# A straight program for a four-layer graph network, with its outer stages run in two halves

## The chip, the cores and the metric

The kernel runs on one core of one Trainium2 chip. A core has five engines that each follow their own instruction stream and meet only through semaphores: TensorE (PE, matmuls, with its weight loads shown as PEld), VectorE (DVE), ScalarE (ACT), GpSimd (POOL) and SyncE (SP, here only a queue that starts DMAs). The metric is the device time of one launch in microseconds; lower is better.

## The reference, cut to what matters

The input is `x` (16 graphs, 512 nodes, 64 features) and one 512 x 512 matrix `adj`. Four layers follow one another, each with a residual and a layer norm over the 64 features:

```python
x = _layernorm(x + _L0_gnn_ref(x, 0, L0_gnn_net_params, adj), axis=-1)
x = _layernorm(x + _L1_gnn_ref(x, adj, L1_gnn_Wh, ...), axis=-1)
x = _layernorm(x + _L2_gnn_ref(x, adj, adj, L2_gnn_weight, L2_gnn_bias), axis=-1)
x = _layernorm(x + _L3_gnn_ref(x, adj, L3_gnn_weight_self, ...), axis=-1)
```

- Layer 0: twice `z = relu((adj @ z) @ W)`.
- Layer 1: graph attention. For each of 8 heads and each graph, `h = x @ W`, scores `h h^T * adj` (zeros masked), a row softmax, and the softmax times `h`; the heads are joined, pass a leaky ReLU, and a ninth attention of the same form gives 64 features.
- Layer 2: `x`, `adj x` and `adj adj x` (each `adj` power counted twice, as both supports are `adj`) times parts of one weight, plus a bias. It is done as two products with `adj` in a row.
- Layer 3: `x @ W_self + (adj @ x) @ W_nb + bias`.

## The kernel before, in words

**Layout.** `X` holds all 512 nodes of all graphs: 4 row blocks `i` of 128 nodes in the partitions, 1024 columns (16 graphs x 64 features). Column half `c` = 0 is graphs 0 to 7, `c` = 1 graphs 8 to 15. Everything else lies in one large buffer, `arena`, whose parts are used again from stage to stage, and in the 8 banks of PSUM (`PS`).

**Outer stages.** A projection stage (`p_stage(s)`, s = 0 to 3) goes over 8 pairs of graphs: PE turns a pair's columns (L919), ACT copies them to `XT` (L519), PE multiplies by the stage's 128 x 128 block-diagonal weights (L932; 1 product for s = 0 and 1, 3 for s = 2, 2 for s = 3), ACT takes the high f16 half (L529) and DVE the low one (L697). A stage of products with `adj` (`a_stage(a)`, a = 0 to 4) makes for each row block `i` and each column half `c` one block of 12 matmuls of 128 x 512 (L951: high x high, high x low, low x high). Each block goes to one of two banks and is taken out by ACT (L553, L560) or DVE (L850, L866). The order on PE is p0, a0, p1, a1, attention, p2, a2, a3, p3, a4, each over all 16 graphs.

**Norms.** A norm (`norm_rows` on DVE, `whole_rows` on POOL, `spread` on ACT) goes over 5 pieces, three of 128 x 1024 and two of 128 x 512: sum of the row (L706), minus the mean (POOL L410, or DVE L711 for the two half pieces), square (ACT L544), sum of squares (DVE L717, L719), square root (ACT L546), reciprocal and one Newton step (DVE L722 to L732 or POOL L416 to L422), and the scaling of the row into `X` (POOL L424 or DVE L735). The next stage starts when `X` is written. While a norm runs, PE gives out matmuls whose results nobody reads (`keep_clock`, L964: 44, 68 and 32 of them).

**Attention.** It runs in steps. A unit is two heads of one graph; it has 4 steps (128 rows each), so 64 units of the 8 heads and 8 units of the ninth attention (two graphs each, "the out phase") give 288 steps. The table `LAG` gives each operation a time in steps after its own unit or row block began; in each step an engine issues the operations whose whole part of the lag falls there, in the order of the fraction. PE per unit: `left` (L995 to L997), `scores` (L1026, L1036) four times, `turn` (L1053) twice, `times_values` (L1071, L1080), `head_out` (L1092), `add_h2` (L1102); in the out phase `rows` (L1111, L1112) and `rows_out` (L1120). ACT: `exps` (L579), `cat_small` (L608), copies. DVE: `scale_max` (L784), `recip` (L795), `cat` (L815), `left_low` (L757), `keep_low` (L822), copies. POOL: `norm` (L464), `negate` (L458), `halves_2` (L474, L477), and once a graph `double` (L444, L446) and `values`. SP sends two of four row blocks of the softmax through a DMA transpose (`send`, L313).

The function `attention` writes out the first two graphs (32 steps), then a hardware loop (`loop`, L85) of 7 iterations of 32 steps, then the drain and the out phase. PE also has loops in `a_stage` and `keep_clock`.

## Time and profile before

| | us |
|---|---|
| median of 3 runs | 1194.95 (1193.62 to 1195.28) |
| the profiled execution | 1193.24 |
| its span, first to last instruction | 1191.4 |
| start to the first matmul of attention | 102.56 |
| attention, to its last matmul | 102.56 to 1035.4 |
| after attention | 1035.4 to 1191.4 |

How to read it: 1.84 us of the profiled execution lie outside the span. Stages are told apart by the times at which PE's lines change. "Idle before" is the time an engine stood still ahead of an instruction, with the one that let it go.

### The profile page before, as it was taken

How to read it: one execution, taken by the hardware profiler on the slowest of the kernel's cores; microseconds unless marked ns; L12 is line 12 of the kernel's file. 1: busy time of each engine (PE TensorE's matmuls, PEld its weight loads, DVE VectorE, ACT ScalarE, POOL GpSimd, SP SyncE). 2: the span in 40 equal slices, each digit the busy share in tenths (PEclk: the TensorE clock that was granted, in tenths of full speed). 3: DMA queues.
4: the chain of work that ended last, by engine and by line, in shares of the span. 5: the costliest groups of instructions: out<-in, count | busy, mean ns of one | idle time of the engine just before them, and what ended most of it. 6: DMA issues, size and time to landing. Idle time of an engine off the chain costs nothing.

```text
span 1191.4 us, 30733 instructions
## 1 busy us (share of the span) xinstructions
PE 1058.0 (89%) x10360; PEld 581.1 (49%) x10360; DVE 933.9 (78%) x2205; ACT 811.3 (68%) x1810; POOL 885.9 (74%) x1251
## 2 busy tenths in 40 slices
PE   6996899998999899898899989989999988789994
PEld 5552444454444454454454544544445555576471
DVE  6156788987888888788888889878888888474757
ACT  4343688887888788787877878878888877332131
POOL 2034888888888888788888888888888888633525
PEclk9998899999999999999999999999999999899997
DMA  6000434446335444334434443453354533100003
GB/s 146 1 1 15 100 82 92 97 81 104 85 81 98 90 96 92 81 80 104 85 80 101 78 99 90 87 100 82 87 99 75 90 81 81 36 1 1 1 1 70
DMA packets 343620, 87.87 MB, mean 74 GB/s; under 512 B 341968, under 2 KB 342992, under 8 KB 343504
## 3 DMA queue, kind: packets, MB, share of 16 engines
q1 hardware_dynamic: 343504, 86.16, 35.7%
q8 instruction: 92, 1.51, 0.6%
q14 instruction: 24, 0.20, 0.1%
HBM read 4.33 MB, written 2.10 MB: 5 GB/s over the span
## 4 chain that ended last, share of the span: by engine, by line
PE 32%; POOL 18%; DVE 17%; issue 17%; ACT 14%; DMA 1%; DVEq 0%; POOLq 0%; ACTq 0%; SPq 0%
POOL arena L464 9%; ACT arena L579 8%; PE PS L1071 6%; PE PS L951 5%; PE PS L1036 5%; DVE arena L784 4%; PE PS L932 4%; PE PS L1080 4%; PE PS L1026 3%; PE PS L1053 3%; DVE arena L803 2%; ACT arena L601 2%; POOL arena L477 2%; POOL negm L458 2%; PE PS L1102 2%
## 5 line engine op out<-in xcount | busy, mean ns | idle before, releaser
L464 POOL TENSOR_SCALAR arena<-arena,rinv 128x512 f32<-128x512 f32 x576 | 418.1, 726 | 88.0 <-DVE rinv L795 46.3
L579 ACT ACTIVATE arena<-arena,negm 128x512 f32<-128x512 f32 x576 | 409.4, 714 | 61.9 <-POOL negm L458 59.0
L784 DVE CUSTOM_DVE_ANT_0 arena<-PS,ADJX 128x512 f32<-128x512 f32 x576 | 370.7, 681 | 4.3 <-PE PS L1036 3.2
L1036 PE MATMUL PS<-arena 64*128 64x512 f16 x1728 | 238.2, 380 | 0.0
L1026 PE MATMUL PS<-MASK,IM 64*128 64x512 bf16 x1152 | 176.1, 382 | 38.5 <-DVE mx L784 28.5
L477 POOL TENSOR_TENSOR arena<-arena 128x512 f16<-128x512 f32 x144 | 163.7, 1157 | 9.4
L1071 PE MATMUL PS<-arena 128*64 128x256 f32 x1152 | 149.5, 404 | 11.7 <-issue 7.4
L1036 PEld LDWEIGHTS PS<-arena 64*128 64x128 f16 x1728 | 89.4, 95 | 99.8 <-issue 3.6
L608 ACT ACTIVATE arena<-PS,bhS 128x512 f32<-128x512 f32 x128 | 80.9, 683 | 75.1 <-PE PS L1092 75.1
L458 POOL TENSOR_TENSOR negm<-zero,mx 128x2 f32<-128x2 f32 x288 | 101.5, 352 | 33.7 <-DVE mx L784 10.8
L1053 PEld LDWEIGHTS PS<-ident,arena 64*128 64x128 f32 x2304 | 83.9, 138 | 83.8 <-issue 83.8
L1071 PEld LDWEIGHTS PS<-arena 128*64 128x64 f32 x1152 | 81.9, 143 | 75.7 <-issue 47.3
L1053 PE MATMUL PS<-ident,arena 64*128 64x64 f32 x2304 | 102.7, 229 | 12.9 <-POOL arena L464 12.8
L764 DVE TENSOR_TENSOR arena<-arena 128x1024 f16<-128x1024 f32 x72 | 109.9, 1526 | 1.2 <-ACT arena L588 0.8
L579 ACT ACTIVATION_READ_ACCUMULATOR arena<-arena,negm 128x1 f32 x576 | 110.0, 191 | 0.0
L795 DVE RECIPROCAL rinv<-rsum 128x2 f32<-128x2 f32 x288 | 46.4, 161 | 79.0 <-ACT arena L579 42.9
L1080 PE MATMUL PS<-arena 128*64 128x256 f16 x1728 | 108.0, 274 | 0.0
L803 DVE COPY arena<-PS 128x512 f32<-128x512 f32 x144 | 98.0, 681 | 9.4 <-PE PS L1053 9.4
L1080 PEld LDWEIGHTS PS<-arena 128*64 128x64 f16 x1728 | 97.3, 111 | 13.0 <-issue 1.6
L951 PE MATMUL PS<-arena,ATh 128*128 128x512 f16 x320 | 95.2, 379 | 3.3 <-ACT arena L560 1.2
L1026 PEld LDWEIGHTS PS<-MASK,IM 64*128 64x128 bf16 x1152 | 43.9, 96 | 96.7 <-DVE mx L784 65.1
L815 DVE SCALAR_TENSOR_TENSOR arena<-PS,bhP,arena 128x512 f32<-128x512 f32 x128 | 89.9, 744 | 0.0
(129 smaller groups left out, 1520.0 us busy)
## 6 DMA issues: line engine op xcount, KB each, us to landing
arena<-arena SPq DMA_TRANSPOSE x320, 2.7
X<-in_x_dram SPq DMA_DIRECT2D x8, 256.0 KB, 5.0
out_dram<-X SPq DMA_DIRECT2D x3, 512.0 KB, 3.8
arena<-in_adj_dram SPq DMA_DIRECT2D x1, 1024.0 KB, 5.6
arena<-in_L_gnn_Wh_dram SPq DMA_DIRECT2D x2, 256.0 KB, 3.7
out_dram<-X SPq DMA_DIRECT2D x2, 256.0 KB, 2.6
arena<-in_L_gnn_W_out_dram SPq DMA_DIRECT2D x1, 256.0 KB, 3.6
arena<-in_L_gnn_weight_dram SPq DMA_DIRECT2D x2, 80.0 KB, 3.5
```

Source lines behind the costliest of these rows:

```text
L458: pool.tensor_tensor(negm[:, r, :], zero[:, :], mx[:, r, :], ALU.subtract).then_inc(S["s_neg"], 1)
L464: last = pool.tensor_scalar(E[:, r, e, :], E[:, r, e, :], rinv[:, r, e:e + 1], P_SCALE, ALU.mult, ALU.mult)
L477: last = pool.tensor_tensor(P16[:, u % 2, 1, 1, e, :], E[:, r, e, :], P16[:, u % 2, 1, 0, e, :], ALU.subtract)
L579: last = act.activation(E[:, r, e, :], E[:, r, e, :], ACT.Exp, bias=negm[:, r, e:e + 1], accum_out=rsum[:, r, e:e + 1])
L784: dve.tensor_tensor_reduce(out=E[:, r, e, :], in0=scores_of(l)[e], in1=ADJX[:, l % NB, :], scale=1.0, scalar=-3.0e38, op0=ALU.mult, op1=AL ...
L803: dve.tensor_copy(probs(u, i, 1), turned(1)).then_inc(S["p_high"], 1)
L951: last = pe.matmul(PS[:, c, :], left[:, j, bass.ds(P * i, P)], right[:, q, j, halfc(c)], start=(k == 0), stop=(k == 3 * NB - 1))
L1026: pe.matmul(bS[e], IM[r, F - F * h:F - F * h + P], MASK[r, i, h, :], start=(h == 0), stop=False, tile_position=(F * e, 0))
L1036: last = pe.matmul(bS[e], left_part[r, u % 2, block], right, start=False, stop=(way == 2), tile_position=(F * e, 0))
L1053: last = pe.transpose(turned(h)[:, j, e, :], E[rows, r, e, P * j:P * j + P], ident[rows, rows], tile_position=(F * h, 0))
L1071: pe.matmul(columns[HALF_ROWS[e], 1], v, PT[:, u % 2, e, j], start=(j == 0), stop=(j == NB - 1), tile_position=(0, F * e))
L1080: last = pe.matmul(columns[HALF_ROWS[e], 0], v, PT16[:, u % 2, part_p, e, j], start=(j == 0 and way == 0), stop=(j == NB - 1 and way == 2) ...
```

## The change

**No loops.** `loop` is gone; attention and the `adj` stages are written out for all iterations, and so are all waits.

**Halves.** Projection, `adj` product and norm are now functions of a half `c`, and the halves are set in turn by hand. The unit of a norm is a piece (row block, half) of 128 x 512. A set `FAST` names the 12 pieces (of 32) that DVE centres and scales itself; POOL does the others. `keep_clock` is gone. The norm of layer 0 for half 1 moves into the attention's first steps (`later_...`), the norm of layer 1 for half 0 into its out phase (`early_...`).

**Weights centred.** For layers 2 and 3 the weights (with the identity added for the residual) and the biases have their mean over the 64 outputs taken off once, at the start. So the last two norms have no row sum and no centring; DVE takes the block out of PSUM straight into `CEN` (`ln_in`). The biases are added by DVE when the pairs are taken out, no more by POOL.

**Loads.** SP now loads the layer 0 weights and the first half of `x` first, then `adj`, then the other half of `x`, then the rest. The buffers have new places in `arena`. `LAG` has new numbers; where they change an order is shown below.

```diff
-    "left": 1.8, "scores": 4.2, "turn": 7.8, "times_values": 12.65, "add_h2": 14.75,
-    "head_out": 13.7, "rows": 12.15,
+    "left": 1.85, "scores": 4.05, "turn": 8.0, "times_values": 12.35, "add_h2": 14.8,
+    "head_out": 13.3, "rows": 11.0,
...
+FAST = {(0, 0, 1), (0, 0, 3), (0, 1, 0), (0, 1, 1), (0, 1, 2), (0, 1, 3), (1, 0, 2), (1, 0, 3), (1, 1, 1), (1, 1, 3),
+        (3, 1, 2), (3, 1, 3)}
...
-            for it in loop(eng, 1, B // 2):
+            for it in range(1, B // 2):
...
+            def norm_half(ln, c):
+
+                ln_in(ln, c, 0)
+                ln_var(ln, c, 0)
+                ln_in(ln, c, 1)
+                ln_inverse(ln, c, 0)
...
+                ln_in(ln, c, 3)
+                ln_inverse(ln, c, 2)
+                ln_var(ln, c, 3)
+                ln_inverse(ln, c, 3)
...
+            def later_root(at, u):
+                if at.heads and isinstance(at.it, int) and at.it == 0 and 1 <= u <= NB:
+                    ln_root(0, 1, u - 1)
...
+            def early_root(at, u):
+                if u in (4, 5):
+                    ln_root(1, 0, 2 * (u - 4))
+                    ln_root(1, 0, 2 * (u - 4) + 1)
...
+            def a_rows(a, c, i):
...
+            pe.wait_ge(S["bd_net"], 4)
+            turn_pair(0, 0)
+            p_half(0, 0)
+            turn_pair(0, 4)
             pe.wait_ge(S["ld_adj"], 16)
...
+            p_half(0, 1)
+            pe.wait_ge(S["at_lo"], NB)
+            for i in range(NB):
+                a_rows(0, 0, i)
...
+            a_rows(0, 1, 0)
+            a_rows(0, 1, 1)
+            turn_pair(1, 0)
+            a_rows(0, 1, 2)
+            a_rows(0, 1, 3)
...
+            p_half(1, 0)
+            a_rows(1, 0, 0)
+            a_rows(1, 0, 1)
+            turn_pair(1, 4)
+            a_rows(1, 0, 2)
+            a_rows(1, 0, 3)
+            p_half(1, 1)
+            for i in range(NB):
+                a_rows(1, 1, i)
...
-            keep_clock(44)
...
-            keep_clock(68)
-            p_stage(2)
-            a_stage(2, projected(2))
-            a_stage(3, lambda c, j: pe.wait_ge(S["q1_lo"], j + 1) if c == 0 else None)
-
-            keep_clock(32)
-            p_stage(3)
-            a_stage(4, projected(3))
+            turn_pair(2, 0)
+            pe.wait_ge(S["g2"], PAIRS)
+            pe.wait_ge(S["u_lo"], UNITS)
+            p_half(2, 0)
+            for i in range(NB):
+                a_rows(2, 0, i)
+            turn_pair(2, 4)
+            p_half(2, 1)
+            for i in range(NB):
+                a_rows(3, 0, i)
+            for i in range(NB):
+                a_rows(2, 1, i)
+            turn_pair(3, 0)
+            p_half(3, 0)
+            for i in range(NB):
+                a_rows(3, 1, i)
+            for i in range(NB):
+                a_rows(4, 0, i)
+            turn_pair(3, 4)
+            p_half(3, 1)
+            for i in range(NB):
+                a_rows(4, 1, i)
```

The order on PE at the end of attention, before (the last `rows_out`, `keep_clock` as a loop, then turns L919 and products L932 of the first pairs):

```order
L1120 MATMUL PS<-IS,arena 128x128 x4
L85 UNCONDITIONAL_BRANCH
L964 MATMUL PS<-MASK,identb 128x512 x4
L85 REGISTER_ALU
L85 COMPARE_AND_BRANCH
L919 MATMUL PS<-ident,X 128x128 x8
L932 MATMUL PS<-BD,arena 128x128 x12
```

and in the changed kernel (L1328 `rows_out`, L1107 turns, L1112 products, L1143 the `adj` blocks):

```order
L1328 MATMUL PS<-IS,arena 128x128 x4
L1107 MATMUL PS<-ident,X 128x128 x8
L1112 MATMUL PS<-BD,arena 128x128 x12
L1107 MATMUL PS<-ident,X 128x128 x4
L1112 MATMUL PS<-BD,arena 128x128 x12
L1107 MATMUL PS<-ident,X 128x128 x4
L1112 MATMUL PS<-BD,arena 128x128 x24
L1143 MATMUL PS<-arena,ATh 128x512 x2
```

The keeping matmuls are gone, and the `adj` blocks come after four pairs, where eight came first.

The order on PE in the out phase, before, from the last of the 16 matmuls of `rows` to the next `times_values` (L1071, L1080):

```order
L1112 MATMUL PS<-IE,arena 128x64
L1026 MATMUL PS<-MASK,IM 128x512 x4
L1036 MATMUL PS<-arena 128x512 x6
L1071 MATMUL PS<-arena 64x2x128 x8
L1080 MATMUL PS<-arena 64x2x128 x24
```

and in the changed kernel (L1320 `rows`, L1234 and L1244 `scores`, L1279 and L1288 `times_values`):

```order
L1320 MATMUL PS<-IE,arena 128x64
L1234 MATMUL PS<-MASK,IM 128x512 x4
L1244 MATMUL PS<-arena 128x512 x6
L1234 MATMUL PS<-MASK,IM 128x512 x4
L1244 MATMUL PS<-arena 128x512 x6
L1279 MATMUL PS<-arena 64x2x128 x8
L1288 MATMUL PS<-arena 64x2x128 x24
```

A second row block's scores now stand between `rows` and the product that needs them.

The order on ACT within a unit of the heads, before (L601 `u_high`, L596 `probs_low`, L608 `cat_small`, L579 `exps`, L572 `left_high`, L588 `high_0`):

```order
L601 ACTIVATE arena<-PS 128x512
L596 ACTIVATE arena<-PS 128x4x2x64
L608 ACTIVATE arena<-PS,bhS 128x512 x2
L579 ACTIVATE arena,rsum<-arena,negm 128x512 x2
L572 ACTIVATE arena<-PS 128x512
L579 ACTIVATE arena,rsum<-arena,negm 128x512 x2
```

and in the changed kernel, in one of the first units, which carries a square (L574) and ends in a square root (L578) of the moved norm (L662 `u_high`, L657 `probs_low`, L640 `exps`, L669 `cat_small`, L633 `left_high`, L649 `high_0`):

```order
L662 ACTIVATE arena<-PS 128x512
L657 ACTIVATE arena<-PS 128x4x2x64
L574 ACTIVATE arena<-arena 128x512
L640 ACTIVATE arena,rsum<-arena,negm 128x512 x2
L669 ACTIVATE arena<-PS,bhS 128x512 x2
L633 ACTIVATE arena<-PS 128x512
L640 ACTIVATE arena,rsum<-arena,negm 128x512 x2
L657 ACTIVATE arena<-PS 128x4x2x64
L640 ACTIVATE arena,rsum<-arena,negm 128x512 x2
L649 ACTIVATE arena<-arena 128x1024
L578 ACT_TABLE_LOAD
L578 ACTIVATE arena<-arena 128x8
```

`cat_small` now follows one pair of exponentials, and a table load stands before the square root (another stands before the next exponential). Over the whole program ACT has 14 table loads in place of 4. PE's order within the heads' units is as before; on DVE `left_low` and `keep_low` each moved ahead of a `scale_max`.

## Rows read from the trace of the kernel before

**Rows 1.** The page: busy time by engine, and the chain by engine.
```profile
PE 1058.0 (89%) x10360; PEld 581.1 (49%) x10360; DVE 933.9 (78%) x2205; ACT 811.3 (68%) x1810; POOL 885.9 (74%) x1251
PE 32%; POOL 18%; DVE 17%; issue 17%; ACT 14%; DMA 1%; DVEq 0%; POOLq 0%; ACTq 0%; SPq 0%
```
**Rows 2.** Busy time by stage: stretch, its length, busy us of each engine, clock, DMA.
```profile
0.00:31.35 31.35, 19.97 (x137) 18.53 (x138) 20.68 (x35) 13.81 (x24) 8.27 (x23) 1.00 0.65 139
31.35:52.30 20.95, 20.88 (x98) 9.27 (x95) 0.94 (x2) 4.81 (x9) 0.00 (x0) 1.00 0.00 0
52.30:64.80 12.50, 11.43 (x97) 10.97 (x98) 4.69 (x7) 8.76 (x16) 0.00 (x0) 1.00 0.01 2
...
86.80:102.56 15.76, 9.64 (x46) 4.21 (x44) 13.07 (x25) 3.52 (x9) 10.20 (x14) 0.94 0.08 17
102.56:128.90 26.34, 19.89 (x131) 7.63 (x131) 15.18 (x43) 16.11 (x36) 13.18 (x22) 0.71 0.18 40
128.90:227.60 98.70, 91.73 (x1002) 47.46 (x1000) 84.95 (x218) 79.63 (x183) 87.34 (x126) 1.00 0.42 92
227.60:834.90 607.30, 556.00 (x6004) 288.50 (x6002) 519.46 (x1309) 488.80 (x1118) 524.74 (x757) 0.99 0.44 90
834.90:933.50 98.60, 93.32 (x1021) 47.96 (x1019) 86.48 (x221) 82.06 (x187) 86.48 (x125) 1.00 0.50 89
933.50:1035.40 101.90, 83.07 (x971) 54.29 (x972) 72.48 (x171) 67.16 (x153) 81.19 (x105) 0.95 0.36 74
1035.40:1052.70 17.30, 14.67 (x68) 6.44 (x67) 13.43 (x16) 4.84 (x7) 13.56 (x17) 1.00 0.00 0
1052.70:1081.00 28.30, 26.99 (x225) 26.55 (x226) 19.41 (x39) 9.79 (x20) 3.13 (x5) 0.94 0.01 1
...
1134.50:1154.20 19.70, 19.68 (x161) 19.33 (x162) 11.27 (x21) 8.40 (x16) 0.00 (x0) 0.91 0.00 1
...
1175.90:1191.40 15.50, 0.00 (x0) 0.00 (x0) 11.08 (x22) 2.21 (x6) 5.40 (x8) 0.61 0.48 109
```
**Rows 3.** The loop's line L85 on PE's queue: all, and the first of attention (min/median/max ns).
```profile
L85 PEldq COMPARE_BRANCH  x58: 76/215/3737, 37.9 to 1172.0; - x58
...
L85 PEldq COMPARE_BRANCH  x1: 3362/3362/3362, 286.9 to 286.9; - x1
```
**Rows 4.** PE in order of time around that branch: start, us, operation, idle before.
```profile
285.57 1.08 PE L1102 MATMUL PS<-arena,WO 128*64 128x512 f32 x4 [0.66 <-DVE arena L822]
...
290.49 0.61 PE L1026 MATMUL PS<-MASK,IM 64*128 64x512 bf16 x4 [2.12 <-DVE mx L784]
```
**Rows 5.** Busy time by engine over one graph of the loop.
```profile
317.40:366.70 49.30, 45.69 (x502) 23.71 (x500) 43.14 (x110) 40.51 (x94) 43.71 (x64) 1.00 0.42 92
```
**Rows 6.** ACT in order of time, `cat_small` of one unit.
```profile
348.45 1.27 ACT L608 ACTIVATE arena<-PS,bhS 128x512 f32<-128x512 f32 x2 [1.24 <-PE PS L1092]
```
**Rows 7.** PE in order of time, out phase.
```profile
961.55 1.95 PE L1071 MATMUL PS<-arena 128*64 128x256 f32 x16 [1.38 <-issue]
```
**Rows 8.** Line L546, square roots of the norms on ACT, ns.
```profile
L546 ACT ACT_TABLE_LOAD  x2: 1283/1283/1283, 76.8 to 1041.7; - x2
```
**Rows 9.** Costs by shape, 1035 to 1192: busy us, mean ns.
```profile
L706 DVE TENSOR_REDUCE arena<-arena 128x8 f32<-128x512 f32 x6 | 4.0, 666 | 0.1
L711 DVE TENSOR_TENSOR arena<-arena 128x512 f32<-128x512 f32 x6 | 4.2, 708 | 0.2
L424 POOL TENSOR_TENSOR X<-arena 128x1024 f32<-128x1024 f32 x9 | 17.1, 1901 | 0.7
```
**Rows 10.** PE in order of time, two pairs of projection stage 2.
```profile
1069.36 2.84 PE L932 MATMUL PS<-BD,arena 128*128 128x128 f32 x24
...
1072.48 2.84 PE L932 MATMUL PS<-BD,arena 128*128 128x128 f32 x24
```
**Rows 11.** SP, the loads of `x`; and the page's DMA issues, a half-row store.
```profile
8.60 8.83 SPq L291 DMA_DIRECT2D X<-in_x_dram  x8
out_dram<-X SPq DMA_DIRECT2D x2, 256.0 KB, 2.6
```
**Rows 12.** The page: a DMA queue, its packets, MB and share of 16 engines.
```profile
q8 instruction: 92, 1.51, 0.6%
```

More of the change, by code:

```diff
@@ L80 @@
 UNIT_STEPS = NB * UNITS
-def loop(eng, first, end):
-    with eng.Fori(first, end) as i:
-        yield i
 def build(nc, x, adj, net, wh, bh, w_out, b_out, w2, b2, w_self, w_nb, b3, out):
@@ L655, in _ @@
+            for p in range(4, PAIRS):
+                low_q(0, p)
             dve.wait_ge(S["ld_adj"], 16)
@@ L985, in _ @@
             pe.wait_ge(S["masked"], 4)
-            keep_clock(44)
+            pe.wait_ge(S["q_done"], 2 * PAIRS)
             AV_AHEAD = before("times_values", "left")
+            assert before("rows", "left") == AV_AHEAD and LAG["rows"] < LAG["times_values"]
             def left(at, u):
```

817 lines of the change are left out of this document (489 added, 328 removed).

## The prediction, made before the changed kernel was run

> **What bounds the kernel now.** I read the page first: PE is busy 89% of the span, but the chain that ended last leans on all engines, a third on PE and 17% each on DVE and on issue [rows 1]. So no engine's total decides, and the stages have to be read one by one; for that I took busy time by stage [rows 2]. Its rows show four kinds of time. The `adj` stages are PE alone (20.95 us for 96 matmuls at full clock, 2.6 us for a block of 12). Around the norms PE has nothing of use: 86.80 to 102.56, 1035.40 to 1052.70 (its 14.67 us are `keep_clock`), and the last 15.50 us with no matmul at all. The heads go by at 98.70 us per 32 steps (two graphs) when written out (128.90 to 227.60) and 98.60 in the last pass, but 607.30 / 6 = 101.2 in between. The out phase with the drain takes 101.90 us with PE at 83.07. Then the views of single places: the branch line, PE in order of time around it, one graph of the loop, ACT's and PE's idle places [rows 3 to 7].
>
> **Loops.** PE's branch back takes 3.36 to 3.74 us in attention [rows 3]; behind it the next scores start 2.12 us late [rows 4], and PE's clock is at the lower of its two levels for a few us (0.99 over the stretch, [rows 2]). It happens 6 times: 607.30 - 6 x 98.65 = **-15.4 us**. The written-out stretch of the same work is the direct measure, so I give it 13 to 17. The Trainium skill (Runtime: NRT & Kernel Launch, Instruction fetch mechanics) says that a taken branch out of the window forces a fetch, and the trace agrees with its 3.4 us.
>
> **Before attention.** `x`'s first half is issued behind 2 loads rather than 12: SP took 8.83 us for 8 parts, 1.1 each, from 8.60 on [rows 11]; now from about 2 to 6.5 us, landing about 11. PE then has the pairs of half 0 (12.50 us for 8, so some 6), the turns of `adj` (3.7) and half 1 (5.4): the first block at 26 instead of 31.35 [rows 2]. From there PE has two `adj` stages (41.9), 8 pairs (10.7), the 4 us of weight turns and products that stood at the start under the loads, two hand-overs of 1.4 (the last pair's low half: one ACT and one DVE operation), and 5 us in p_half(1, 1), where DVE has sums, centrings and inverses of the first norm between the low halves. That is 26 + 65 = 91, less the two turns issued early, 89.5. The first norm's half 0 (about 17 us of DVE work) fits beside, so attention starts there: 89.5 - 102.56 = **-13** (-8 to -18, as the DVE work costs 0 or twice what I say). The filling stretch of 26.34 us ran at clock 0.71 after PE had idled; now PE comes from matmuls: **-2** (0 to -5).
>
> **Layer 0's norm, half 1, inside the heads.** All four pieces are in `FAST`: per piece DVE has 3 x 0.71 and 2 x 0.67 [rows 9], and about 1.2 of small operations, 4.7 in all, 19 us. DVE is idle (49.30 - 43.14) / 4 = 1.5 us a unit [rows 5], spread over 7 units 11 us. ACT gets a square (0.6), a root (0.2) and two table loads of 1.28 [rows 8] in each of 4 units, 3.4, against 2.2 of idle [rows 5]. Summed: 8 us that DVE cannot hide, 3 to 5 of ACT, partly at the same time: **+11** (0, if the slow filling steps swallow it, to +20, if each is served alone). ACT's loads are the part I trust least. The Trainium skill (ScalarE: Activation LUTs, What ACT_TABLE_LOAD costs) states 2.66 us for every switch, with a drain. The trace has 1.28, so the measurement decides; 10 more loads would by the skill be 13.8 us dearer, 1138 in place of 1125 if none hides.
>
> **Order within the heads.** One graph takes 49.30 with PE at 45.69 [rows 5], so 3.6 us is all that an order can give. `add_h2` waits 0.66 once a graph for `keep_low` [rows 4], which moves ahead of two operations: gone. ACT stands idle 1.24 for `head_out` ahead of `cat_small` [rows 6] while the next exponential is ready; now that goes first, and rows reach POOL sooner. What stays is PE's own wait for `scale_max`, since PE's order is the same. I take -0.7 a graph on 16 graphs: **-11**. Ends: the 3.6 cannot go whole, -25; `cat_small` now comes up to 1.4 later and `add_h2` waits for it, +8.
>
> **Out phase.** `times_values` waits 1.38 after `rows` [rows 7], for two ACT copies and `rows_low`. One more row block of scores (1.1 us) now lies between. 8 units x 1.2 = -9.6; `early_...` adds 12 us of DVE and 7 of POOL, but from step 31 of 32, in the drain where both idle: +1. **-9** (-2, if POOL with 81.19 of 101.90 is next, to -14).
>
> **After attention.** PE has 24 blocks x 2.6 = 62.3, 8 pairs of stage 2 at 3.12 [rows 10] = 25.0, 8 of stage 3 at 19.70 / 8 less the start = 2.2 [rows 2] = 17.8: 105. Work of the other half now covers the norms. What is late is each hand-over: a block's last result goes through `again` or a norm before ACT, in order, copies the next pair, and a last pair's low half before the block. I count p(2,0) to block 2.1, block to p(2,1) 2, to p(3,0) 2, to p(3,1) 3, p(3,1) to block 1.5, and 2 for DVE, which has three copies a pair and the norm of layer 1 in p(2,0): 12.5. One us for `take_out` first. At the end a piece of 512: out of PSUM 0.7, square 0.6, sum 0.9, root 0.2, the inverse with scaling 1.5, behind another piece's 1.0, store 2.6 [rows 11]: 7.5. Sum 126 against 1191.4 - 1035.4 = 156: **-30** (-22 with hand-overs of double size, -36 with half). Of this, the centred weights take 4 POOL passes of 1.9 [rows 9] and more out of each norm; they matter in the tail alone, where 15.50 shrinks to 7.5.
>
> **Sum.** -15.4 - 13 - 2 + 11 - 11 - 9 - 30 = -69.4. From the profiled 1193.24 (1.84 us outside the span, kept) that is 1123.8. The median of the runs shown is 1.7 higher, 1194.95, so I say **1125**. The terms with all ends good sum to 1193 - 17 - 18 - 5 - 25 - 14 - 36 = 1078, all bad to 1193 - 13 - 8 + 20 + 8 - 2 - 22 = 1176; they are separate causes, so the forecast's own range is 1108 to 1142.
>
> **Rivals.**
> 1. *The order pays more.* If the exponential ahead of `cat_small` keeps POOL and DVE in front, PE's idle in a graph falls from 3.6 to 1.6 and 16 graphs give -32 rather than -11; 1104. For it: 1.24 us idle on ACT in each unit. Against: PE's waits for `scale_max` are of PE's own order.
> 2. *Halves trade one wait for another.* Hand-overs of 4 to 5 us each (five after attention, three before: +16), and the table loads stop ACT so that the in-order queues hold PE in each of the five places (+10): 1151. For it: each engine is an in-order queue, and DVE has 17 us of norm to weave into p_half(1, 1). Against: between the handed-over parts lie 10.4 us blocks.
> 3. *The straight stream stalls (slower).* Before, 92 packets on the instruction queue [rows 12] served a body that repeats. If a straight PE stream of 2000 matmul and load records per 98.7 us is not fetched ahead, each stop costs what the branch does, 3.6 us. From 3 such stops in each of 7 passes the gain of 70 is eaten (75.6); with 4 it is 1125 + 101 = 1226. Against: two written-out stretches at 98.6 and 98.7. The Trainium skill (same page and section) puts a block at 256 instructions and calls its crossing mostly hidden; by its figure unhidden blocks would be 8 a pass, 1327.
> 4. *The moved norm and new order cancel the loop gain in the heads* (no -15, e.g. as `LAG` fits worse): 1140; inside the range.
>
> **Chances.** Forecast 0.58, rival 1 0.17, rival 2 0.16, rival 4 0.07, rival 3 0.02. The range for 8 in 10 is 1100 to 1150: it takes in rival 1's centre, rival 4 and half of rival 2. About 0.2%, 2.4 us, is what a measurement can tell from no change. Faster by more 0.97, within 0.01, slower 0.02.
>
> **What would show it.** The profile after should have PE's first attention matmul (`left`) at 85 to 94; no branch rows of over 1 us and no stretch of the heads above 99 per 32 steps once the moved norm is past; the first 32 steps after filling slower by some 11 us than the next; units of the out phase at 12.5 in place of 13.7; 14 table loads at 1.28; PE's last matmul some 7.5 us ahead of the end; about 118 us from the last `rows_out` to PE's last matmul. It would be wrong if PE's gaps lie at instructions that wait for nothing in the heads (rival 3), if the gaps between halves pass 4 us (rival 2), or if a graph takes under 48 us (rival 1).

## The result, and the profile after

The changed kernel takes 1168.48 us, median of 4 (1165.15 to 1170.03), against 1195.12 (1193.62 to 1198.36) for the kernel before on the same chip: ratio 0.9777, 95% interval 0.9762 to 0.9792. It is faster, by 27 us where I forecast 70; 1168 lies outside my range of 1100 to 1150. The profiled execution took 1165.15, its span 1163.4, which is 28.0 less than the 1191.4 before. The page of the changed kernel, the lines that answer to [rows 1] and [rows 12], and two groups that come back below (columns: line, engine, operation, count | busy us, mean ns | idle before, releaser):

```profile
span 1163.4 us, 29101 instructions
PE 1019.5 (88%) x10216; PEld 562.6 (48%) x10216; DVE 943.8 (81%) x2275; ACT 824.9 (71%) x1848; POOL 860.8 (74%) x1271
...
q8 instruction: 82, 1.34, 0.5%
...
PE 34%; DVE 22%; POOL 20%; issue 11%; ACT 11%; SPq 1%; DVEq 0%; DMA 0%; ACTq 0%; POOLq 0%
...
L640 ACT ACTIVATE arena<-arena,negm 128x512 f32<-128x512 f32 x576 | 409.2, 713 | 154.5 <-POOL negm L480 152.1
...
L1234 PE MATMUL PS<-MASK,IM 64*128 64x512 bf16 x1152 | 175.1, 382 | 34.7 <-DVE mx L945 33.2
```

"issue" fell from 17% of the chain to 11%, and DVE rose from 17% to 22%, POOL from 18% to 20%: with the loops gone, more of the chain is waits between engines. I count a unit from its first `times_values` matmul (unit 0 to 71) and cut both executions there. Busy time by stage of the changed kernel (stretch, length, PE, PEld, DVE, ACT, POOL, clock, DMA share, GB/s), the rows that answer to [rows 2]:

```profile
25.35:87.15 61.80, 55.89 (x315) 32.38 (x312) 34.13 (x73) 23.70 (x45) 13.64 (x20) 1.00 0.03 6
87.15:114.00 26.85, 16.21 (x134) 7.02 (x133) 21.50 (x55) 17.76 (x41) 13.43 (x21) 0.87 0.18 40
114.00:223.60 109.60, 93.59 (x1002) 48.82 (x1000) 97.25 (x250) 92.33 (x197) 89.48 (x127) 0.98 0.44 83
223.60:820.10 596.50, 552.45 (x6003) 284.75 (x6001) 524.30 (x1311) 485.21 (x1117) 526.43 (x757) 0.99 0.42 92
820.10:919.10 99.00, 93.25 (x1021) 47.81 (x1020) 87.81 (x218) 82.21 (x191) 86.56 (x125) 1.00 0.41 89
919.10:1029.76 110.66, 81.80 (x962) 53.23 (x963) 83.80 (x202) 72.76 (x161) 91.78 (x120) 0.94 0.33 68
```

The kernel before, cut at the same events, the out phase ending at its last `rows_out` (1034.27 in its trace; its unit 64 began at 934.20):

| stretch | before | after | change | forecast |
|---|---|---|---|---|
| to the first `left` | 102.56 | 87.15 | -15.4 | -13 |
| filling | 26.34 | 26.85 | +0.5 | -2 |
| units 0 to 8 | 98.7 | 109.6 | +10.9 | +11 less a share of the order |
| units 8 to 56 | 607.3 | 596.5 | -10.8 | -15.4 - 8.4 |
| units 56 to 64 | 99.3 | 99.0 | -0.3 | a share of the order |
| units 64 to last `rows_out` | 100.1 | 110.7 | +10.6 | -9 |
| from there to the end | 157.1 | 133.6 | -23.5 | -30 |

A second execution of the changed kernel (r_after, below) took 593.9 us in units 8 to 56, -13.4 where the table has -10.8, and 111.0 in units 0 to 8:

```profile
223.50:817.40 593.90, 549.53 (x6000) 284.98 (x6000) 524.18 (x1309) 484.44 (x1116) 526.77 (x757) 1.00 0.42 92
```

Its twelve graphs there (four units each) take 49.26 to 49.75 us; in the first execution two take 50.9, with the granted clock at its lower level (about half) for 3 us in each.

By the table the start and the moved norm were sized rightly. Of the 41 us missed in the first execution, 15 to 18 lie in the heads, 20 in the out phase and 6 to 7 after attention. The experiments ask these three questions in turn.

### The profile page after: what moved, and what is told of

It is laid out like the page before. It is cut to its first block, busy times and chain, and to the rows that moved or that the text cites. A ratio compares the mean times of both kernels' runs of the same rounds, so it can differ in the third digit from the quotient of the medians.

```text
span 1163.4 us, 29101 instructions
## 1 busy us (share of the span) xinstructions
PE 1019.5 (88%) x10216; PEld 562.6 (48%) x10216; DVE 943.8 (81%) x2275; ACT 824.9 (71%) x1848; POOL 860.8 (74%) x1271
## 4 chain that ended last, share of the span: by engine, by line
PE 34%; DVE 22%; POOL 20%; issue 11%; ACT 11%; SPq 1%; DVEq 0%; DMA 0%; ACTq 0%; POOLq 0%
POOL arena L486 11%; PE PS L1143 7%; ACT arena L640 7%; DVE arena L945 6%; DVE arena L976 5%; PE PS L1279 5%; PE PS L1244 4%; PE PS L1310 4%; POOL arena L499 4%; PE PS L1112 4%; PE PS L1261 3%; PE PS L1288 3%; PE PS L1234 3%; POOL negm L480 2%; POOL arena L496 2%
## 5 line engine op out<-in xcount | busy, mean ns | idle before, releaser
L640 ACT ACTIVATE arena<-arena,negm 128x512 f32<-128x512 f32 x576 | 409.2, 713 | 154.5 <-POOL negm L480 152.1
L486 POOL TENSOR_SCALAR arena<-arena,rinv 128x512 f32<-128x512 f32 x576 | 426.9, 741 | 82.8 <-DVE rinv L956 41.0
L945 DVE CUSTOM_DVE_ANT_0 arena<-PS,ADJX 128x512 f32<-128x512 f32 x576 | 372.2, 684 | 1.2 <-issue 0.6
L1244 PE MATMUL PS<-arena 64*128 64x512 f16 x1728 | 237.9, 381 | 0.0
L1234 PE MATMUL PS<-MASK,IM 64*128 64x512 bf16 x1152 | 175.1, 382 | 34.7 <-DVE mx L945 33.2
L499 POOL TENSOR_TENSOR arena<-arena 128x512 f16<-128x512 f32 x144 | 165.0, 1166 | 5.8
L1279 PE MATMUL PS<-arena 128*64 128x256 f32 x1152 | 141.9, 388 | 11.3 <-DVE arena L932 6.3
L1244 PEld LDWEIGHTS PS<-arena 64*128 64x128 f16 x1728 | 86.5, 95 | 103.5 <-issue 4.5
L480 POOL TENSOR_TENSOR negm<-zero,mx 128x2 f32<-128x2 f32 x288 | 98.4, 342 | 40.2 <-DVE mx L945 19.2
L1261 PE MATMUL PS<-ident,arena 64*128 64x64 f32 x2304 | 103.4, 230 | 15.7 <-POOL arena L486 15.6
L1279 PEld LDWEIGHTS PS<-arena 128*64 128x64 f32 x1152 | 79.4, 138 | 71.8 <-issue 42.9
L640 ACT ACTIVATION_READ_ACCUMULATOR arena<-arena,negm 128x1 f32 x576 | 109.1, 189 | 0.0
L1288 PE MATMUL PS<-arena 128*64 128x256 f16 x1728 | 106.9, 273 | 0.0
L1143 PE MATMUL PS<-arena,ATh 128*128 128x512 f16 x320 | 96.4, 383 | 9.9 <-DVE arena L757 9.9
L964 DVE COPY arena<-PS 128x512 f32<-128x512 f32 x144 | 98.7, 685 | 6.4 <-PE PS L1261 6.0
L1288 PEld LDWEIGHTS PS<-arena 128*64 128x64 f16 x1728 | 96.1, 110 | 11.9 <-issue 0.4
L925 DVE TENSOR_TENSOR arena<-arena 128x1024 f16<-128x1024 f32 x72 | 96.6, 1342 | 0.8 <-ACT arena L649 0.8
L657 ACT ACTIVATE arena<-PS 128x512 f32<-128x512 f32 x144 | 84.2, 584 | 7.9 <-PE PS L1261 5.7
L1234 PEld LDWEIGHTS PS<-MASK,IM 64*128 64x128 bf16 x1152 | 45.7, 96 | 88.2 <-DVE mx L945 67.1
```

Source lines behind the costliest of these rows:

```text
L480: pool.tensor_tensor(negm[:, r, :], zero[:, :], mx[:, r, :], ALU.subtract).then_inc(S["s_neg"], 1)
L486: last = pool.tensor_scalar(E[:, r, e, :], E[:, r, e, :], rinv[:, r, e:e + 1], P_SCALE, ALU.mult, ALU.mult)
L499: last = pool.tensor_tensor(P16[:, u % 2, 1, 1, e, :], E[:, r, e, :], P16[:, u % 2, 1, 0, e, :], ALU.subtract)
L640: last = act.activation(E[:, r, e, :], E[:, r, e, :], ACT.Exp, bias=negm[:, r, e:e + 1], accum_out=rsum[:, r, e:e + 1])
L945: dve.tensor_tensor_reduce(out=E[:, r, e, :], in0=scores_of(l)[e], in1=ADJX[:, l % NB, :], scale=1.0, scalar=-3.0e38, op0=ALU.mult, op1=AL ...
L1143: last = pe.matmul(of_bank(m), left[:, j, P * i:P * i + P], right[:, q, j, halfc(c)], start=(k == 0), stop=(k == 3 * NB - 1))
```

## Experiments

Times below are medians of 4 (of 5 for e4). Each kernel was measured beside the kernel before on the same chip (medians 1190.77 to 1193.7), and the ratio to it is given with its 95% interval; across chips the ratios compare better than the times. The changed kernel run again (r_after) took 1166.17 (ratio 0.9774, 0.9756 to 0.9792). In its two executions the first unit begins 2.4 us apart (114.0 and 116.4), so I read stage lengths more than sums.

**Expected of that run (r_after):**

> The changed kernel once more, on the same chip as the three others of this group, as their measure. 1165 to 1169 by every theory.

### The loops: what does writing them out cost?

`wait_at_ends` issues a wait only if its count is a plain number. In the loop it is a register expression, so nothing is issued; written out, every pass has them. e4 is the kernel before with all its loops written out, f1 the same without those waits in the seven passes that were the loop.

```diff
-    with eng.Fori(first, end) as i:
-        yield i
+    for i in range(first, end):
+        yield i
```
```diff
-            if isinstance(value, int):
+            if isinstance(value, int) and not middle[0]:    # f1, f2, g1: set in passes 1 to 7
                 wait(eng, name, value)
```

> The kernel before with all loops written out and nothing else changed. Theory A (each back branch of the attention's loop costs PE its fetch and a short time at the lower clock, a straight stream costs nothing in its place): the six stretches of 32 steps go from 101.2 to 98.7 us, the time from 1195 to about 1180 (1178 to 1183). Rival B (a straight stream of all engines is itself slower, because more of it has to be fetched and more waits stand in it, and this ate what the new order should have given): 1188 to 1200, with stretches of 32 steps at 99.5 or more.

> The kernel before written out, but in the seven passes that were the loop only the waits that the loop had: those that the code puts in where a count is a plain number (wait_at_ends) are left out there. Theory F (the written-out kernel lost 0.55 us a graph, 49.31 to 49.9, because each operation of DVE and ACT with a second or third wait starts later, by about 0.1 us, and these stand on the way from recip to scale_max to the next scores): a graph at 49.3 again, 1180 to 1183 against 1187.5 with all waits. Rival B (the straight stream is slower through its fetching): no change, 1186 to 1189, a graph at 49.9.

Measured: e4 1187.47 (ratio 0.9962, 0.9948 to 0.9976), f1 1176.11 (0.9865, 0.9848 to 0.9881). Each kernel's page, and units 8 to 56 and one graph in the middle, e4 first:

```profile
span 1188.5 us, 29269 instructions
229.20:830.40 601.20, 554.57 (x6004) 285.47 (x6002) 522.04 (x1311) 491.34 (x1117) 529.07 (x757) 0.99 0.46 91
579.20:629.10 49.90, 45.93 (x504) 23.64 (x502) 43.51 (x110) 40.92 (x94) 44.01 (x64) 1.00 0.51 91
```
```profile
span 1173.8 us, 28041 instructions
227.50:817.40 589.90, 547.94 (x6003) 289.97 (x6001) 507.75 (x1309) 487.99 (x1117) 528.08 (x757) 1.00 0.46 92
571.30:620.43 49.13, 45.67 (x504) 24.11 (x502) 42.31 (x110) 40.68 (x94) 44.03 (x64) 1.00 0.50 92
```

The traces hold 1232 more waits in e4 (504 on ACT, 504 on DVE, 224 on POOL; four of its matmul records are missing, so the pages differ by 1228); the arithmetic is the same. They cost 0.77 us in the graph shown and 11.3 us in units 8 to 56. That is most of the 14.7 by which these two executions differ; their medians differ by 11.4. About 2.4 of the 11.3 are two graphs of e4 at 51.15 us, in which the clock fell for 3 us; its others take 49.4 to 50.2 where eleven of f1's twelve take 49.1. e4 thus ended at the edge of its rival theory (1188 to 1200), not at the 1180 that the removed branches alone would give, and f1 went 4 us below the 1180 to 1183 expected of it. Without the waits the loop's removal brings 607.3 - 589.9 = 17.4 in units 8 to 56, more than my 15.4; with them 6.1. DVE shows how they act. In e4 an operation starts only after the one ahead of it has ended (351.38 + 0.17, then 351.62), in f1 it starts before that (351.53 + 0.17 = 351.70, the next at 351.62):

```profile
351.38 0.17 DVE L795 RECIPROCAL rinv<-rsum 128x2 f32<-128x2 f32 x1 [0.56 <-POOL arena L464]
351.62 0.69 DVE L784 CUSTOM_DVE_ANT_0 arena<-PS,ADJX 128x512 f32<-128x512 f32 x1
```
```profile
351.53 0.17 DVE L799 RECIPROCAL rinv<-rsum 128x2 f32<-128x2 f32 x1
351.62 0.67 DVE L788 CUSTOM_DVE_ANT_0 arena<-PS,ADJX 128x512 f32<-128x512 f32 x1
```

Of the 192 reciprocals in units 8 to 56, the next DVE operation starts before the end of 191 in f1 and of all 192 in the looped kernel, but of only 88 in e4. That this lost overlap is the whole mechanism is argued; that the waits are the cost is shown by the two runs. The trace of before had a sign of it which I read past. Its last two graphs of the heads, of which the second is 0.8 us longer:

```profile
834.90:884.13 49.23, 45.64 (x502) 23.83 (x500) 42.99 (x110) 40.52 (x94) 43.64 (x64) 1.00 0.46 92
884.13:934.20 50.07, 47.68 (x521) 24.13 (x519) 44.13 (x112) 42.24 (x97) 43.49 (x63) 1.00 0.54 86
```

The records of the loop's own line say where the written-out code lies. PE enters the loop at 188.1 and leaves it at 894.1:

```profile
L85 PEldq MOVE  x1: 29/29/29, 188.1 to 188.1; - x1
L85 PEldq COMPARE_BRANCH  x1: 83/83/83, 894.1 to 894.1; - x1
```

So the first of the two graphs is all loop, and 40 of the 50 us of the second are the written-out drain with its waits. The drain has other work too, so it proves nothing alone. But neither stretch of my "direct measure" was straight code throughout: 128.90 to 227.60 is loop from 188.1 on, and 834.90 to 933.50 is loop up to 894.1. The straight part of the one and the loop part of the other:

```profile
128.90:188.10 59.20, 54.86 (x597) 28.35 (x597) 51.28 (x130) 47.27 (x107) 52.56 (x75) 1.00 0.44 95
834.90:894.10 59.20, 54.61 (x600) 28.59 (x599) 52.44 (x133) 48.99 (x113) 52.72 (x76) 1.00 0.48 94
```

Up to 188.1 ACT, DVE and POOL have 124 waits, nearly the 140 of as long a stretch in the middle of e4, and still keep the loop's pace: the first graph takes 49.29 there (49.55 in e4, whose later ones take 49.9). Why the waits cost next to nothing in the first pass stays open.

### The order: what is it worth with and without those waits?

```diff
 LAG = {   # e1, g1: all numbers that both kernels have, set back
-    "left": 1.85, "scores": 4.05, "turn": 8.0, ... "exps": 5.5, ... "keep_low": 16.45, ...
+    "left": 1.8, "scores": 4.2, "turn": 7.8, ... "exps": 6.15, ... "keep_low": 18.7, ...
```

> The changed kernel with the numbers of the lag table of before for every operation that both have; the moved norm parts keep theirs. Theory A (the new order gives nothing in the heads, 49.33 us a graph against 49.32, because cat_small behind an exponential makes add_h2 late in every unit while keep_low is won once a graph; and moving rows in the out phase only swaps the wait ahead of times_values for one ahead of turn): within 4 us of the changed kernel, 1165 to 1173. Rival B (the new order is worth about 0.7 us a graph, but the straight stream costs as much): 10 to 20 us slower than the changed kernel, 1178 to 1188.

> The changed kernel with the same waits left out in the seven passes. Theory F: 0.4 to 0.6 us less for each of the 14 graphs, a graph at 48.8 to 48.9, 6 to 8 us less than the changed kernel on the same chip. Rival B: no change within 1.5 us. Rival G (the new order had already moved the waiting operations off that way): 0 to 3 us less.

> The changed kernel with the kernel before's order numbers, and without the semaphore waits that the written-out middle passes carry and the loop did not. Theory W (the two are separate costs: the added waits take 11.4 us from the old order, as between the straight kernel before with and without them, and with them gone the old order is good again): 1178.4 - 11.4 = 1167, of which the new order without those waits (1162.9) is only 4 us better. Rival O (what the new order gains has nothing to do with those waits; they cost 3.3 us in the changed kernel whichever order it has): 1178.4 - 3.3 = 1175.

| us, ratio | added waits there | added waits gone (middle) |
|---|---|---|
| old order numbers | e1 1178.39, 0.9890 | g1 1167.14, 0.9773 |
| new order numbers | again 1166.17, 0.9774 | f2 1162.92, 0.9750 |

So over the whole program the order is worth about 12 us with the waits (14 by the ratios) and 3 to 4 without them; the waits cost 11 us with the old order (14 by the ratios) and 3 with the new. The two gains are largely the same time: the new order mostly covers what the waits cost. g1 met its first theory (1167). f2 was to be 6 to 8 us faster by its first theory and gained 3, as its third one said (0 to 3). e1 fell into the range of its rival (1178 to 1188), but not for that rival's reason of 0.7 us a graph: in units 8 to 56 e1 takes 598.0 where the second execution of the changed kernel takes 593.9, 0.3 a graph; the rest of the 12 lies in the stages around. Without the waits the new order brings nothing there: g1 took 590.7, f2 591.7. The clock has a part in that. In f2 the graph 322.20 to 372.70 takes 50.50 in place of 49.05, with the granted clock at its lower level for about 3.5 of them (0.53 over 342.20 to 345.70), after PE stood still 1.44 us for the copy ahead of `head_out`:

```profile
322.20:372.70 50.50, 47.14 (x502) 24.46 (x500) 42.82 (x110) 40.41 (x94) 43.93 (x64) 0.97 0.42 90
...
340.62 0.39 PE L1304 MATMUL PS<-arena,WH 64*128 64x512 f16 x2 [1.44 <-DVE arena L973]
342.41 1.03 PE L1238 MATMUL PS<-MASK,IM 64*128 64x512 bf16 x4 [0.34 <-DVE mx L949]
```

The four matmuls of the last row took 1.03 us; elsewhere in the same trace they take 0.61. The same idle time is there in every graph of f2, and most pass without a fall; of the twelve graphs from unit 8 to 56 two have one (50.54 and 50.51 us, the others 49.02 to 49.19). The two cost 3.0 us; without them f2 would stand 2 us ahead of g1. In f1, with 0.89 at this place (once 1.26), all twelve take 49.11 to 49.51 and none has a fall. What decides between the graphs with a fall and those without stays open.

Next, the two places to which I had given the order's gain.

```diff
-    "keep_low": 16.45,      # e8          -    "exps": 5.5,       # e7
+    "keep_low": 18.7,                      +    "exps": 6.15,
```

> The changed kernel with the order number of keep_low back at 18.7 from 16.45. The forecast's reading (the place costs 0.66 us once a graph, 14 graphs in the middle): 1166.2 + 9 = 1175, with add_h2 waiting for keep_low once a graph again. Rival (add_h2 has another wait, for cat, at the same place, and the two are served together): 1166 to 1169.

> The changed kernel with the order number of exps back at 6.15 from 5.5, so that each exponential stands behind cat_small, left_high and probs_low again on ScalarE. The forecast's reading (the exponential ahead is what the order gains, and the price is cat coming later by 0.3 to 0.4 us a unit ahead of add_h2): 1170 to 1178, with add_h2's wait for cat gone. Rival (the other numbers are set to exps at 5.5, and a single one put back does more harm than all of them, as with the row numbers): over 1180.

Measured: e8 1169.70 (0.9803, 0.9778 to 0.9827), e7 1216.32 (1.0200, 1.0183 to 1.0217). PE in order of time (start, us, operation, idle before), the changed kernel, then e8, at the same place of a graph:

```profile
530.27 1.08 PE L1310 MATMUL PS<-arena,WO 128*64 128x512 f32 x4 [0.30 <-DVE arena L976]
```
```profile
489.95 1.08 PE L1310 MATMUL PS<-arena,WO 128*64 128x512 f32 x4 [0.73 <-DVE arena L983]
```

The wait for `keep_low` (0.66 before [rows 4], 0.73 here) had indeed gone, but a wait for `cat` of 0.30 stands there now. Its price is 0.23 us a graph (49.56 in e8 for 49.33), not 0.66; e8 ended just above its rival's 1166 to 1169. e7 went to its rival (over 1180): 52.24 us a graph. On PE, `scores` wait 1.28 in three of four units where they wait 0.33 to 0.34 in the changed kernel:

```profile
465.00 0.61 PE L1234 MATMUL PS<-MASK,IM 64*128 64x512 bf16 x4 [1.28 <-DVE mx L945]
...
478.46 0.61 PE L1234 MATMUL PS<-MASK,IM 64*128 64x512 bf16 x4 [1.28 <-DVE mx L945]
```

One number of the old set, put back alone, costs 50 us; the whole old set costs 12. The numbers are one arrangement, and a single one can't be priced as if the others stood still.

### Table loads of ScalarE

e6 computes every square root of the norms as a plain copy (its output is therefore another), which takes 13 of 14 table loads away. e5 takes the four roots of layer 0's moved norm in one place.

```diff
-  act.activation(st(ln, c, i, 4), st(ln, c, i, 3), ACT.Sqrt)                 # e6
+  act.activation(st(ln, c, i, 4), st(ln, c, i, 3), ACT.Copy)
-  if at.heads and ... at.it == 0 and 1 <= u <= NB: ln_root(0, 1, u - 1)      # e5, inverses after it
+  if at.heads and ... at.it == 0 and u == 2: ln_root(0, 1, i) for all i
```

> The changed kernel with a copy in place of every square root of the norms, so it computes other numbers there; the copy is in the exponential's table, and the ten added table loads (and the four old ones but the first) fall away. Theory A (the moved norm stretches the first eight units of the heads by 11 us through ACT's loads and DVE's work about equally): the first 32 steps from 109.6 to about 104 us, the drain 2 to 3 us shorter, in all 1158 to 1162. Rival D (the loads are hidden in ACT's idle time, DVE's work is all of the stretch): less than 3 us in all, 1165 to 1168. Rival E (the loads are all of it): the first 32 steps at 99 to 101 us, in all 1152 to 1157.

> The changed kernel with the four square roots of layer 0's norm, half 1, taken together in one unit of the heads rather than one in each of four units: 6 table loads fewer (8 in place of 14). All loads away made the first eight units 5.2 us shorter (109.6 to 104.4). Theory A: each load pair stops ACT 2.6 us and PE gets about half of it, so three pairs fewer give 2.5 to 4 us. Rival H (ACT's stop is only paid once, as long as the ring of 8 row blocks is not run dry, and a burst of four roots and the three inverses behind it costs the same): within 1 us.

Measured: e6 1161.74 (0.9756, 0.9736 to 0.9776), e5 1163.71 (0.9759, 0.9739 to 0.9779, against 0.9774 for the changed kernel beside it). e6's units 0 to 8 take 104.4, against 109.6 and 111.0 in the two executions of the changed kernel, so the loads cost 5 to 7 us there (forecast 3 to 5):

```profile
115.70:220.10 104.40, 92.63 (x1003) 49.42 (x1001) 97.92 (x250) 81.22 (x189) 90.81 (x127) 1.00 0.45 87
```

The drain, expected 2 to 3 us shorter in e6, is not: from unit 64 to the last matmul of `rows_out` it takes 111.4, the changed kernel 111.5 and 111.4. e5's gain of 2.5 us (1.8 by the ratios) lies within the intervals; its units 0 to 8 take 108.5. The loads, ns, in the changed kernel (x7, x6 more on the exponential's line, and the first at the start), answering to [rows 8]:

```profile
L578 ACT ACT_TABLE_LOAD  x7: 1283/1283/1283, 69.7 to 1015.5; - x7
```

### The out phase

Three sets of order numbers: those of the rows, of the moved norm, and of `halves_2`.

```diff
 # e2                                  # e3 (g3: + 4)                 # h1
-"rows": 11.0, "rows_sb": 11.1,        -"early_sum": 15.5, ...        -"halves_2": 7.7
-"rows_low": 12.05, "leaky": 18.0,     +"early_sum": 23.5, ...        +"halves_2": 8.6
+"rows": 12.15, "rows_sb": 11.8,        (all early_... + 8)
+"rows_low": 11.9, "leaky": 15.9, (and add_x 19.45)
```

> The changed kernel with the seven early_ lags (layer 1's norm, half 0) raised by 8 steps, two units of the out phase later, behind the last scores. Theory A (the moved norm parts stand in the in-order queues of DVE and ACT ahead of the last scale_max, exps and rows_low, and stretch the last two units of the out phase from 12.9 and 12.4 to 20.5 and 15.3 us): these two units fall back to about 13, and the norm then ends some 2 to 6 us later than PE wants it; 1160 to 1165 in place of 1168. Rival C (the drain is long because DVE and POOL have that much more work there, wherever it stands): the wait only moves behind the last rows_out, 1167 to 1172.

> The changed kernel with only the order numbers rows, rows_sb, rows_low, leaky and add_x set back. Theory R (in the out phase the row block moved ahead of times_values only trades a wait of 1.38 us there for one of 1.35 us ahead of turn): the last unit of attention starts within 2 us of the changed kernel's, and the time is 1165 to 1169. Rival (this chain carries most of the 12 us that the old order numbers cost together, through the leaky and row results of each unit): 1173 to 1178, with the out units over 14.5 us each.

> The changed kernel with the order number of halves_2 at 8.6 in place of 7.7, so that on GpSimd the next head's norm and negate come before the 3.9 us of halves_2. Theory P (in the out phase turn waits 1.35 us a unit because norm stands behind halves_2, which nothing needs yet): that wait goes in 6 units, -8, and in the heads ACT waits less for negate: 1152 to 1160. Rival (the transposed copies that halves_2 feeds then land too late for times_values, which waits instead): 1166 to 1180, with idle time of PE ahead of times_values.

Measured: e3 1170.97 (0.9827, 0.9810 to 0.9843), e2 1186.39 (0.9933, 0.9917 to 0.9950), h1 1254.88 (1.0547, 1.0529 to 1.0564). The changed kernel first; one middle unit, then the last two:

```profile
956.61 0.71 PE L1261 MATMUL PS<-ident,arena 64*128 64x64 f32 x16 [1.35 <-POOL arena L486]
960.61 1.73 PE L1279 MATMUL PS<-arena 128*64 128x256 f32 x14 [0.46 <-issue]
...
1000.20 1.04 PE L1234 MATMUL PS<-MASK,IM 64*128 64x512 bf16 x4 [3.40 <-DVE mx L945]
1008.75 1.95 PE L1279 MATMUL PS<-arena 128*64 128x256 f32 x16 [3.54 <-DVE arena L932]
...
1019.61 1.11 PE L1261 MATMUL PS<-ident,arena 64*128 64x64 f32 x16 [4.41 <-POOL arena L486]
1024.00 3.61 PE L1279 MATMUL PS<-arena 128*64 128x256 f32 x16 [2.31 <-DVE arena L932]
```

Two things happened. In a middle unit the 1.38 us ahead of `times_values` [rows 7] are down to 0.46, but 1.35 now stand ahead of `turn`, for POOL's `norm` (L486): a unit takes 13.85 in place of 13.67. And the three units from 68 to 71, 38.9 us before, take 49.5: layer 1's first norm stands in the in-order queues ahead of `scale_max` and `rows_low`. DVE ahead of the 3.40 in the rows above, waiting for the norm's square and doing its sums (L822) before the `scale_max` (L945):

```profile
996.57 0.69 DVE L822 TENSOR_REDUCE arena<-arena 128x8 f32<-128x512 f32 x1 [0.96 <-ACT arena L574]
...
998.85 0.68 DVE L945 CUSTOM_DVE_ANT_0 arena<-PS,ADJX 128x512 f32<-128x512 f32 x1
```

In e3, with that norm two units later, the same three take 41.8. So the norm costs about 8 us here where I had said 1. e1 prices both parts of the term, as it has the norm at this place and the old order: its middle units take 13.6, so the new order brings nothing there (13.85), its last three take 52.4, and its whole phase 112.3. Against 100.1 before, the norm with the old order costs 12, and the new order takes 1.6 off. e3 gives all of it back behind attention, and 5 us more (its rival, 1167 to 1172, was met), as the next stage's first turn finds the norm not ready:

```profile
1033.96 1.94 PE L1107 MATMUL PS<-ident,X 128*128 128x128 f32 x8 [11.52 <-DVE X L842]
```

e2 was taken by the rival and beyond it: 1186 where the old order as a whole takes 1178. Its units 8 to 56 take 594.0 us for the 593.9 of the changed kernel's second execution; from unit 64 to 71 it takes 122.0 in place of 105.0, with waits like these:

```profile
1005.72 3.68 PE L1279 MATMUL PS<-arena 128*64 128x256 f32 x16 [3.17 <-issue]
...
1029.34 3.27 PE L1279 MATMUL PS<-arena 128*64 128x256 f32 x16 [7.26 <-DVE arena L932]
```

So the place of the rows, `leaky` and `add_x` is worth 17 us in these units with the other new numbers; my reading that it only trades one wait for another fell. h1 fell too, in the rival's place and at six times its highest price. `halves_2` feeds the DMA that turns the softmax; 0.9 steps later it lands late for `times_values` (L1288) in most units, in the heads as well, and a graph takes 55 us:

```profile
512.46 1.50 PE L1288 MATMUL PS<-arena 128*64 128x256 f16 x24 [1.25 <-DMA arena<-arena]
...
526.37 0.85 PE L1288 MATMUL PS<-arena 128*64 128x256 f16 x12 [1.68 <-DMA arena<-arena]
```

That `norm` behind `halves_2` makes the 1.35 us ahead of `turn` is thus what the order of POOL's rows suggests, and stays unproved: the one edit tried moved more than it. h1 only shows that this place can't be had so.

### After attention

```diff
+            keep_clock(block_of(2, 0, 0), 16)    # h2: before the block behind p_half(2, 0)
+            keep_clock(block_of(4, 1, 0), 16)    # h2: before turn_pair(3, 4)
```
```diff
             norm_half(3, 0)       # h4, ACT: take_xt 4 to 6 and take_q 4 now stand among its last two pieces,
             take_xt(3, 4)         # and on DVE take_pair(3, 4) ahead of its last ln_var
```

> The changed kernel with 16 idle-time matmuls of 128x512 (about 3.4 us each time) before the first block of adj behind p_half(2, 0) and before pair 4 of stage 3, where PE idles 4.16 and 5.10 us and the granted clock then falls to its lower level for some microseconds. Theory K (about 3.7 us of the 7 missed after attention are that clock): 1166.2 - 3 = 1163. Rival (the fillers only take the place of idle time, and push the turn of pair 4 back): 1166 to 1168.

> The changed kernel, but on ScalarE and VectorE the copies of pair 4 of stage 3 stand ahead of the last two pieces of norm (3, 0) instead of behind them. Theory F (the 5.10 us of idle PE before that pair are the in-order queue of ScalarE, not the work itself): the pair's products start about 4 us sooner and the clock doesn't fall: 1166.2 - 5 = 1161. Rival (the pieces of norm (3, 0) that now come later hold VectorE in the next pairs, so the last block of adj starts as late as before): 1165 to 1167.

Measured: h2 1163.07 (0.9767, 0.9750 to 0.9783), h4 1159.58 (0.9736, 0.9720 to 0.9752). PE and ACT of the changed kernel at the longest gap:

```profile
1048.09 1.01 PE L1143 MATMUL PS<-arena,ATh 128*128 128x512 f16 x2 [4.16 <-DVE arena L757]
...
1132.54 3.78 PE L1112 MATMUL PS<-BD,arena 128*128 128x128 f32 x16 [5.10 <-ACT arena L549]
...
1129.41 0.63 ACT L574 ACTIVATE arena<-arena 128x512 f32<-128x512 f32 x1 [0.38 <-DVE arena L801]
1131.79 0.21 ACT L578 ACTIVATE arena<-arena 128x8 f32<-128x8 f32 x1 [1.75 <-DVE arena L824]
1131.90 1.06 ACT L549 ACTIVATE arena<-PS 128x512 f32<-128x512 f32 x2
```

The turned pairs lay ready in PSUM; ACT stood still 1.75 us for a sum of squares on DVE, took a root that only the final store of half 0 needs, and then copied the pairs (L549). In h4 the copy starts at 1129.91, and the gap is 0.25:

```profile
1130.57 2.05 PE L1126 MATMUL PS<-BD,arena 128*128 128x128 f32 x16 [0.25 <-ACT arena L549]
```

From the last `rows_out` to the end: changed kernel 133.6 and 133.5, h2 130.2 (1034.13 to 1164.3), h4 126.7 (1032.79 to 1159.5). The 16 matmuls of the group take 2.05 in h4 and in h2, 3.78 in the changed kernel, where the granted clock is 0.50 over 1132.54 to 1136.10. So h2 won what was expected of the clock in its stage (3.3), but three graphs of its attention took 50.8 to 51.0, and its time alone (ratio 0.9767 for 0.9774) does not tell it from the changed kernel. h4 took 6.8 off the stage, 5 expected.

### Together

> The changed kernel without the added waits in the middle passes and with the four square roots of layer 0's norm in one place. Separate savings (they lie in different passes, 3.2 and 2.5 us): 1166.2 - 5.7 = 1160.5. Rival (both take the same idle time of ACT in the first two passes): 1163.

> As the one before it, with layer 1's first norm four steps (one unit) later in the out phase. Theory Q (its operations stand in the in-order queues ahead of scale_max and rows_low in the last two units, 10 us in all; moved eight steps later the last unit started 8.7 us sooner, but the norm was then late for the stage behind): four steps later gives back about half of it and the stage behind still finds the norm nearly done: 1160.5 - 3 = 1157.5. Rival (what is taken from the units is given back one to one behind them): 1160 to 1165.

> The changed kernel without the added waits in the middle passes, with the four square roots together, the filler before the first block behind p_half(2, 0), and pair 4 of stage 3 ahead of the last pieces of norm (3, 0). If the savings are separate: 1160.6 - 1 - 5 = 1154.6. Rival (the end is set by the norm's pieces and stores, so that the last two save nothing): 1160.

g2 came to 1160.62 (0.9716, 0.9700 to 0.9732), g3 1164.21 (0.9743, 0.9727 to 0.9759), h3 1153.13 (0.9682, 0.9666 to 0.9699). g2 met its 1160.5: as far as the intervals tell, those two savings add up. Layer 1's norm four steps later (g3) made the last units shorter and the stage behind longer, as its rival said. h3 (f2's waits, e5's roots, h4's order and h2's first filler) beats both kernels: 1153.13 us against an expected 1154.6, 38 better than the kernel before and, by the ratios, 11 better than the changed kernel. From its last `rows_out` (1028.87) to the end it takes 125.2 where the changed kernel took 133.6; the filler leaves 0.71 of the 4.16 us of idle time, at full clock:

```profile
1030.00:1047.20 17.20, 16.14 (x130) 13.78 (x127) 13.47 (x22) 6.22 (x11) 3.82 (x5) 1.00 0.01 1
...
1047.20 0.59 PE L1169 MATMUL PS<-arena,ATh 128*128 128x512 f16 x2 [0.71 <-DVE arena L774]
```

## Why the prediction was wrong, by its steps

- **Before attention (-13; -15.4) and the moved norm (+11; +10.9)** were right, the second by its halves too: e6 gives ACT's loads 5 to 7 and leaves 5.7 for the norm's other work. Its first sign, the first `left` at 85 to 94, came (87.15); so did the 14 table loads.
- **Filling (-2; +0.5).** PE still idles up to 4.64 us in it: it waits for DVE's scores and POOL there, whatever clock it has (0.87, where it was 0.71). Small.
- **Loops (-15.4).** The mechanism was right and worth 17.4; the step that failed is "the written-out stretch of the same work is the direct measure". Half of it was loop code (from 188.1 and up to 894.1), and its longest straight part, the first pass, shows no cost of its waits; so it priced the branches that went and not the waits that came: removing the loop turns the counts into numbers and adds 1232 of them, 11.3 us in the middle with the old order and, in the second execution, 2.2 with the new.
- **Order in the heads (-11).** The order is worth 12 us over the whole program, but against the added waits, and only 4 of them in units 8 to 56. In the middle loops and order together came to -10.8 (-13.4 in the second execution) where I had summed 23.8: I added two gains of which one pays for the other. Rival 4 named this ("`LAG` fits worse") and gave it 1140 and 0.07; its place was right, its reason was not. The two places I argued from are wrongly sized: `keep_low` 0.23 a graph, the exponential not separable from the rest.
- **Out phase (-9; +10.6)**, the largest miss. The step "`early_...` adds 12 us of DVE and 7 of POOL, but from step 31 of 32, in the drain where both idle: +1" failed: 8 us by e3, 12 by e1, as the norm's pieces stand in order ahead of what PE waits for; engines idle in sum aren't idle at that moment. And 8 x 1.2 = 9.6 for the row block came to 1.6 with the rest of the order (e1), and to nothing in a middle unit, since a wait ahead of `turn` took its place.
- **After attention (-30; -23.5).** The gaps sum to 14.0 where I said 13.5, so the hand-overs were right as a sum, with two at 4.16 and 5.10 past the 4 us that I had named as rival 2's sign. What the sum lacked is the clock behind them (about 3.3, h2), a tail of 8.6 for 7.5, and, as what is left over, some 1.6 us of matmuls beyond its 105. The 5.10 was no necessity (h4).
- **Rivals.** Rival 3, the stalled straight stream, did not come: no stretch of the middle shows it. Rival 1 did not either; no graph took under 49. Rival 2 came in part: two of the five hand-overs after attention, and the table loads cost 5 to 7 us for the 10 that it gave them.

The range was too narrow for two reasons. Its terms were taken as separate causes, where the loops' removal and the order draw on the same few us that PE stands idle in a graph. And the moved norm's cost in the out phase had no bad end of its own size: the term's worst case was -2, and +10.6 came.

## What to carry to other kernels

When a loop is written out, compare the instruction counts per pass as well as the branches: guards of the form "if the count is a constant" switch on, and here they ate two thirds of the gain. Two edits that both fill the idle time of one cycle are not summed; the larger gain is the forecast until a row shows two separate idle times (here 17.4 for the loops alone without the waits, 15.6 with the new order too). Work that is moved into a drain is priced by what stands behind it in each in-order queue, not by that queue's idle share; and before an engine waits for a last result, let it first serve the copies that the next stage wants.
